# The causal mask of the maximum pass, moved from TensorE to VectorE

### What does this kernel compute?

```python
scores = jnp.einsum('bqhd,bkhd->bhqk', q, k)                       # 16 heads of 16
scores = scores + jnp.einsum('bqr,bkr->bqk', q_rope, k_rope)[:, None]
scores = scores / scale
causal = jnp.triu(jnp.ones((Tt, Tt), dtype=bool), k=1)
scores = jnp.where(causal[None, None], -jnp.inf, scores)
w = jax.nn.softmax(scores, axis=-1)
attn = jnp.einsum('bhqk,bkhd->bqhd', w, v).reshape(Bb, Tt, D_MODEL)
return attn @ W_o
```

### What was edited?

The mask matmuls and their constant `maskq` are gone. A wide constant `causal` (128 x 512 float32, zero but for its last 128 columns, which hold the triangle of -1e30) takes their place, and VectorE adds it in the same operation that takes the maximum, once for each tile of queries, with an elementwise result in bfloat16 that nobody reads (`masked`). The maxima are negated where they leave the transpose. A group's units are now three for each head (tiles 0 and 1 together, tile 2, tile 3) and the transpose is a thirteenth; before, the 128-wide tiles of four heads shared one unit and one reduction, and the 256-wide tiles of two heads another.

```diff
-        maskq = sb("maskq", [P, P], BF16)
+        causal = sb("causal", [P, T])
+        masked = sb("masked", [P, 2, T], BF16)
...
-        N_MX = 3 * GH
+        N_MX = 3 * GH + 1
...
+        def unit(p):
+
+            hq, part = divmod(p - (p > 2), 3)
+            return hq, ((0, 1), (2,), (3,))[part]
...
@@ vector: maximum
-                        ins = nc.vector.tensor_copy(nmaxT[:], bank[0:GH * TT, 0:P])
-                    elif p == 0:
-                        ins = nc.vector.tensor_reduce(to[:, :, 0], bank[:].rearrange("p (h k) -> p h k", h=GH),
-                                                      AX_X, ALU.max, negate=True)
-                    elif p < 4:
-                        h = p - 1
-                        ins = nc.vector.tensor_reduce(to[:, h:h + 2, 1], bank[:].rearrange("p (h k) -> p h k", h=2),
-                                                      AX_X, ALU.max, negate=True)
-                    elif p < 8:
-                        ins = nc.vector.tensor_reduce(to[:, p - 4, 2:3], bank[:, 0:3 * P], AX_X, ALU.max, negate=True)
-                    else:
-                        ins = nc.vector.tensor_reduce(to[:, p - 8, 3:4], bank[:], AX_X, ALU.max, negate=True)
-                    ins.then_inc(mx_free, 1)
+                        nc.vector.tensor_scalar(nmaxT[:], bank[0:GH * TT, 0:P], -1.0, None, ALU.mult).then_inc(mx_free, 1)
+                        return
+                    hq, tiles = unit(p)
+                    if use >= 2:
+                        dve.wait_ge(mx_free, use - (2 if G and p in (3, 4) else 1))
+                    at = 0
+                    for i in tiles:
+                        n = P * (i + 1)
+                        last = nc.vector.tensor_tensor_reduce(masked[:, (p - (p > 2)) % 2, at:at + n], bank[:, at:at + n], causal[:, T - n:T],
+                                                              1.0, MASKED, ALU.add, ALU.max, nmax[:, g % 2, hq, i:i + 1])
+                        at += n
+                    last.then_inc(mx_free, 1)
...
@@ tensor: maximum
-                        for k, hq in enumerate(heads):
-                            slot = GH * g + hq
-                            nc.tensor.matmul(out[:, k * n:(k + 1) * n], qs[0:KC, slot, i * P:(i + 1) * P],
-                                             ks_hi[0:KC, slot, 0:n], start=True, stop=False)
-                            last = nc.tensor.matmul(out[:, (k + 1) * n - P:(k + 1) * n], identb[:], maskq[:],
-                                                    start=False, stop=True)
+                        hq, tiles = unit(p)
+                        slot = GH * g + hq
+                        at = 0
+                        for i in tiles:
+                            n = P * (i + 1)
+                            last = nc.tensor.matmul(out[:, at:at + n], qs[0:KC, slot, i * P:(i + 1) * P],
+                                                    ks_hi[0:KC, slot, 0:n], start=True, stop=True)
+                            at += n
```

More of the change, by code:

```diff
@@ L973, in _ @@
                 nc.gpsimd.memset(power[:], -0.5).then_inc(var_eps, 1)
-                nc.gpsimd.memset(maskq[:], 0.0).then_inc(set_up, 1)
+                nc.gpsimd.memset(causal[:], 0.0).then_inc(set_up, 1)
                 pool.wait_ge(set_up, 1)
-                nc.gpsimd.affine_select(out=maskq[:], in_=maskq[:], compare_op=ALU.is_ge, fill=MASKED,
+                nc.gpsimd.affine_select(out=causal[:, T - P:T], in_=causal[:, T - P:T], compare_op=ALU.is_ge, fill=MASKED,
                                         base=0, pattern=[[-1, P]], channel_multiplier=1).then_inc(set_up, 1)
@@ L1101, in maximum @@
                     dve.wait_ge(mx_ready, use + 1)
-                    to = nmax[:, g % 2]
                     if p == 2:
@@ L1164, in body @@
                             p = 3 * hq + j
-                            if mb < NB or mg == 0 and p == 2:
-                                maximum(mb, mg, p)
+                            if p == 2 and (mb < NB or mg == 0):
+                                maximum(mb, mg, 2)
+                            if mb < NB:
+                                maximum(mb, mg, p + (p > 1))
                             if hq == 1 and before[0] >= 0:
@@ L1205, in _ @@
                 dve.wait_ge(w_loaded, 16 * N_W_LOADS)
+                dve.wait_ge(set_up, 2)
                 second_part(0, U_Q0)
@@ L1219, in _ @@
                 for g in range(2):
-                    for p in range(3 * GH):
+                    for p in range(N_MX):
                         if g or p != 2:
@@ L1317, in _ @@
             def _(pe):
-                ident, identb = const["ident"], const["identb"]
+                ident = const["ident"]
                 def project(b, u, c=None):
@@ L1438, in body @@
                             p = 3 * hq + j
[L1439 to L1442, removed]
+                            if mb < NB and p == 0:
+                                stacked(mb, mg)
+                            if p == 2 and (mb < NB or mg == 0):
+                                maximum(mb, mg, 2)
+                            if mb < NB:
+                                maximum(mb, mg, p + (p > 1))
                             if b and (s, j) in OUTPUT:
```

### Where does the old version spend its time?

How to read it: one execution, slowest core, us unless ns; L and a number is a source line. 1 busy time by engine, 2 the same in 40 slices (tenths; PEclk the granted TensorE clock), 3 DMA queues, 4 the chain that set the end, 5 groups by cost and what they waited for, 6 DMA issues and landing times. The chain is left out here.

```text
span 1484.7 us, 28864 instructions
## 1 busy us (share of the span) xinstructions
PE 1305.4 (88%) x9190; PEld 813.9 (55%) x9190; DVE 1073.2 (72%) x3099; ACT 797.9 (54%) x1734; POOL 710.8 (48%) x1155
## 2 busy tenths in 40 slices
PE   5884995498999999999999999999999975884995
PEld 4663774245555555556555555556555534663773
DVE  6996795366767767767777777777776725996885
ACT  5883563234555545545555554555545535883663
POOL 3775676314434434434434434344344322775675
PEclk9997998699999999999999999999999997997998
DMA  5453563354554554555456456445544403443663
GB/s 192 151 175 123 173 193 102 111 145 111 138 150 126 141 143 130 146 129 154 134 130 166 126 133 167 126 126 160 143 127 132 101 29 110 152 143 119 176 198 97
DMA packets 150999, 205.14 MB, mean 138 GB/s; under 512 B 19946, under 2 KB 125954, under 8 KB 150722
## 3 DMA queue, kind: packets, MB, share of 16 engines
q1 hardware_dynamic: 121282, 118.04, 26.4%
q0 software_dynamic: 28416, 84.19, 22.4%
q10 hardware_dynamic: 1152, 1.07, 0.2%
HBM read 82.84 MB, written 72.13 MB: 104 GB/s over the span
## 5 line engine op out<-in xcount | busy, mean ns | idle before, releaser
L1280 ACT ACTIVATE at_probs<-bank 128x512 f32<-128x512 f32 (+1 forms) x768 | 396.4, 526 | 425.3 <-PE bank L1398 421.2
L1005 POOL TENSOR_SCALAR_AFFINE_SELECT at_probs<-at_probs 128x256 f32<-128x256 f32 x512 | 196.0, 406 | 526.0 <-ACT at_probs L1280 526.0
L1396 PE MATMUL bank<-at_qs,at_ks_hi 97*128 97x512 f16 (+3 forms) x1024 | 308.2, 301 | 3.5 <-ACT at_probs L1280 2.2
L1398 PE MATMUL bank<-at_qs,at_ks_lo 96*128 96x512 f16 (+3 forms) x1024 | 280.7, 300 | 0.0
L1381 PE MATMUL bank<-at_ks_hi,at_qs 96*128 96x128 f16 (+3 forms) x1024 | 272.3, 298 | 6.1 <-issue 4.1
L1117 DVE TENSOR_REDUCE at_nmax<-bank 128x1 f32<-128x512 f32 x256 | 173.0, 684 | 40.9 <-PE bank L1383 36.6
L1115 DVE TENSOR_REDUCE at_nmax<-bank 128x1 f32<-128x384 f32 x256 | 140.2, 551 | 83.3 <-PE bank L1383 78.8
L1383 PE MATMUL bank<-at_maskq,identb 128*128 128x128 bf16 x1024 | 199.1, 220 | 0.0
L687 PE MATMUL bank<-ffn_we,f_sxT 128*128 x576 | 161.2, 405 | 8.7 <-issue 7.9
L1396 PEld LDWEIGHTS bank<-at_qs,at_ks_hi 97*128 97x128 f16 x1024 | 100.0, 98 | 114.7 <-issue 48.1
L1412 PE MATMUL bank<-at_probs,at_v 128*32 128x512 f32 (+3 forms) x2048 | 153.2, 440 | 5.1 <-DVE at_res L1152 3.7
(11 more groups left out here) (144 smaller groups left out, 2271.3 us busy)
## 6 DMA issues: line engine op xcount, KB each, us to landing
f_srow<-routed SPq DMA_DIRECT2D x144, 130.0 KB, 2.4
at_qs<-at_rot_q POOLq DMA_DIRECT2D x64, 256.0 KB, 3.2
at_ks_hi<-at_rot_k_hi POOLq DMA_DIRECT2D x64, 256.0 KB, 4.5
at_ks_lo<-at_rot_k_lo POOLq DMA_DIRECT2D x64, 256.0 KB, 5.5
f_x<-in_x SPq DMA_DIRECT2D x16, 512.0 KB, 4.1
at_x<-x SPq DMA_DIRECT2D x16, 512.0 KB, 5.1
scratch_k_hi<-at_k_hi SPq DMA_DIRECT2D x32, 256.0 KB, 5.5
scratch_k_lo<-at_k_lo SPq DMA_DIRECT2D x32, 256.0 KB, 5.2
```

The lines of the kernel that those rows point to most:

```text
L1005: nc.gpsimd.affine_select(out=tiles, in_=tiles, compare_op=ALU.is_ge, fill=0.0, base=0, pattern=[[0, 2], [1, P]], channel_multiplier=-1).t ...
L1280: nc.scalar.activation(probs[:, g % 2, hq, at:at + n], SC[(s + j) % 2][:, 0:n], ACT.Exp, scale=SCALE).then_inc(probs_ready, 1)
L1396: nc.tensor.matmul(bank[:, at:at + n], ks_hi[:, slot, keys], qs[:, slot, kt * P:T], start=True, stop=False)
L1398: last = nc.tensor.matmul(bank[:, at:at + n], ks_lo[:, slot, keys], qs[0:KC, slot, kt * P:T], start=False, stop=True)
```

### How fast was the old version?

| what | value |
|---|---|
| median of 3 runs | 1491.7 us (1488.07 to 1493.0) |
| the profiled execution, its time / its span | 1486.41 us / 1484.7 us |
| busy over the whole span: PE, DVE, ACT, POOL | 1305.4, 1073.2, 797.9, 710.8 us |
| attention, stretch 500 to 750 us: PE, DVE, ACT, POOL busy | 247.08, 188.27, 132.25, 110.08 us |
| attention, stretch 750 to 1000 us: PE, DVE, ACT, POOL busy | 247.39, 183.85, 131.14, 105.93 us |
| granted TensorE clock in both stretches | 1.00 of full speed |
| last maximum units (512 columns) of 141 heads | in those 500 us |

### What did the forecast say?

TensorE was taken to bound the attention, only just ahead of VectorE. Removing the mask matmuls frees some 57 us, more than half lost again to VectorE's delays, so 24 us gained: 1468 us, range 1438 to 1530 us.

### What happened to the run time?

Run time went down by 2.5%.

The changed kernel takes 1453.8 us (median of 4 runs, 1451.2 to 1455.1), the kernel before 1491.1 us in the same comparison: a ratio of 0.975, 95% interval 0.9728 to 0.9772, or 37 us less.

A forecast was written before the change was run, and what follows sets the result against it.

The forecast's parts named there:

- What TensorE saves: Attention on TensorE: dropping 1,023 mask matmuls, 0.06 us each, saves about 0.22 us a head, some 57 us, all on the path.
- VectorE's new load: Attention on VectorE: separate tiles add 48 us, second instructions 79 us; its share goes from 2.64 to about 3.1 us a head.
- a second instruction of each: VectorE's fused operation: a short extra instruction for the maximum, taken as 77 ns, four for each head, +79 us.
- TensorE would be held up through the three banks of maxima: Heads with more VectorE than TensorE work: with three banks the delay reaches TensorE, losing more than half of 57 us.
- The forecast's strongest rival: Fused operation costs 0.2 us more a tile, VectorE becomes the bound at 3.63 us a head: 1530 us; slower by over 0.3%: 0.32.

### Why was the prediction right in direction and short in size?

**The main cause.** The kernel became 37 us faster because TensorE, which was busy for 247 of 250 us in the attention, lost the 1,024 mask matmuls. With these matmuls put back and everything else as changed, the kernel took 1490.2 us against 1486.7 us of the kernel before, ratio 1.0014; with them taken out of the old kernel alone, VectorE's reductions untouched, it took 1442.7 us, ratio 0.9709. The forecast of a gain, and its cause, held; it said 24 us and the chip gave 37. VectorE's new work gave back some 6 of the 44 us that the removal alone makes: with plain reductions in the new units, the mask left out, the kernel took 1445.9 us.

On the chips of these runs the kernel before took 1486.7 or 1487.0 us, and the changed kernel, by its ratio of 0.975, about 1450 us. Heads are timed from the first score matmul of one to that of the next.

**What TensorE saves was sized too small.** The forecast took 0.06 us for each mask matmul, 0.22 us for a head and 57 us in all. There was more. Where no wait comes in, a head with two float32 projections went from 3.72 to 3.38 us with the mask matmuls out, 0.34 us and not 0.22. Each group of float32 matmuls behind a mask matmul had taken another 0.05 us: two float32 matmuls in a row took 1.07 us behind a mask matmul at 699.96 us in the kernel before, and 1.02 us behind the maximum's own matmul in the changed one:

```profile
699.96 1.07 PE L1338 MATMUL bank<-at_xT,at_w_down 128*128 128x512 f32 x2
```

```profile
656.62 1.02 PE L1345 MATMUL bank<-at_xT,at_w_q 128*128 128x512 f32 x2
```

A batch has 16 such places and 64 mask matmuls of 0.056 us each, so by this estimate 64 x 0.056 + 16 x 0.05 = 4.4 us of a batch, about 70 us in all, were there to be had. Of these 2.5 us a batch were gained; the other 1.9 us, 30 us in all, went into new waits.

**VectorE's new load was sized far too large.** The forecast had 1.94 us for the four tiles of a head, which the durations bear out (684 + 547 + 418 + 278 = 1.93 us), and 77 ns more for a second instruction of each. The second instruction exists, 82 ns long, but starts together with the next operation and costs almost nothing there. The Trainium skill, "VectorE: DVE Perf Modes", section "Two Vector instructions with no wait between them", says that an operation that also writes out its accumulator is two instructions, the main one and an accumulator read; the trace agrees, 1,024 pairs in place of 704 reductions being the 1,344 instructions more. VectorE's busy time rose by 17.5 us over the kernel, not by 127. With plain reductions in the same units it was busy for 393.4 of 500 us, with the fused ones for 399.1.

**That TensorE would be held up through the three banks of maxima did not happen.** This was the step with which the forecast gave back more than half of the gain, 33 of 57 us. In the changed kernel neither the matmuls of the maximum nor their weight loads have a row that waits for VectorE between 500 and 1000 us; over the whole attention the matmuls wait so for 1.2 us and the weight loads for 8.9 us. There was a loss, and that its size, 30 of some 70 us, is near the forecast one is luck, as its causes are others. One is ScalarE: TensorE alternates between two score banks, and the mask matmuls had filled the time in which ScalarE read the other one. TensorE's matmuls, which had no row of waits for exponentials in the kernel before, waited for them for 5.6 us in 500 us. With the exponentials half as wide the kernel took 1427.1 us, 23 us below the changed kernel. By the times of the heads 1.57 us of a batch were won so: 0.96 us in heads that wait for ScalarE, some 15 us of the kernel, and 0.61 us, some 10 us of the kernel, in the ninth head, which waits for a DMA, as told below.

**VectorE's lateness does reach TensorE, on a detour.** With half of each maximum left out the kernel took 1434.4 us, 15 us below the changed kernel, so its load is not free. One part is shown: ScalarE, in program order, waits 0.51 us in each batch for VectorE's last rotary operation and then frees a score bank late. With the rotation one slot earlier, and nothing else, that wait was gone, the fourth head fell from 3.11 to 2.62 us and the kernel took 1444.1 us, ratio 0.9711 against 0.975. This wait of ScalarE was there in the kernel before as well, 4.6 us in 500 us in both, where no matmul of TensorE waited for exponentials. The other part is the ninth head, where TensorE stands for 0.7 us in each batch ahead of the first maximum of the next batch:

```profile
731.20 0.38 PE L1398 MATMUL bank<-at_qs,at_ks_lo 96*128 96x512 f16 x1
732.00 0.33 PE L1382 MATMUL bank<-at_ks_hi,at_qs 96*128 96x128 f16 x2 [0.42 <-issue]
```

The profile names no releaser. The program has it wait for three transfers of rotary rows that GpSimd issues, and for two of other rows that SyncE issues. The last of GpSimd's is issued here, and lands after 4.6 us:

```profile
727.34 0.63 POOL L1019 DMA_DIRECT2D at_ks_lo<-at_rot_k_lo  x1
```

```profile
at_ks_lo<-at_rot_k_lo POOLq DMA_DIRECT2D x1, 256.0 KB, 4.6
```

The trace's semaphore events have this landing at 731.91 us, 0.09 us ahead of the matmul, and SyncE's at 727.02. In each of ten batches of the changed kernel the matmul starts 0.09 us behind the last rotary landing and about 5 us or more behind SyncE's, and so it does in the kernel before with the mask matmuls out. With them in, the landing was 0.16 to 0.27 us ahead of the matmul in nine of ten batches, and TensorE went on without a stop: this transfer had come just in time. So it is the DMA that ends the wait, 0.7 us of the 1.9 us that a batch lost. No run moved the transfer alone. The wait fell from 0.7 to 0.5 us with half maxima and to 0.1 us with half exponentials: GpSimd issues these transfers in program order behind a layer norm step that takes VectorE's statistics and behind its work on ScalarE's exponentials.

**The way to a slower kernel did not come in.** The forecast's strongest rival had VectorE become the bound, because the fused operation costs 0.2 us more for a tile than a plain reduction of its width; it differed by at most 6 ns (418 against 412 ns at 256 columns).

### What carries over to other kernels?

When a full engine gives up short work, ask what that work covered: waits for others that cost nothing before will now be seen, here ScalarE's turn on two score banks and one DMA for each batch, together 30 of some 70 us. Look for a late result not only in the direct hand-over but in every engine that takes it in program order ahead of something urgent; moving one producer by one slot gave 6 us. An instruction's duration is not its price: compare the start of one to the start of the next, on the engine itself, before you add it to a load.

### What did the runs show of the hardware?

- The read of VectorE's accumulator (82 ns) starts together with the next operation where that one follows at once; a row of 128- and 256-column fused operations goes on at 0.21 and 0.35 us a step, less than their durations of 278 and 418 ns.
- An add with maximum from PSUM and a float32 SBUF operand, with a bfloat16 result, is as fast as a plain maximum reduction from PSUM: 684 against 684 ns at 512 columns, 418 against 412 at 256.
- A group of float32 matmuls behind a mask matmul (bfloat16, 128 columns) takes about 0.05 us more than one behind a float16 matmul of 256 or 384 columns (0.91 against 0.86 us, for two of 512 columns, from the start of the first to the next other matmul). Whether that comes from the columns or from the type was not separated.
- A wait of a weight load is not TensorE's loss: with half exponentials such waits for ScalarE summed to 23.6 us in 500 us (100 times, at most 0.2 us each), and the kernel was 23 us faster than the changed one, where they summed to 21.5 us.
